# Second cross-attention with two heads side by side on TensorE, and a last choosing of one batch

### Which function is being tuned?

```python
q = (ln @ Wq).reshape(b, m, h, d)                      # h = 8, d = 64
k = jnp.concatenate([k_x, k_l], axis=2)                # 128 + 128 keys
v = jnp.concatenate([v_x, v_l], axis=2)
sim = jnp.einsum('bhid,bhjd->bhij', q, k)
attn = jax.nn.softmax(sim, axis=-1)
out = jnp.einsum('bhij,bhjd->bhid', attn, v)
return out @ Wo
...
x = _layernorm(x + _L1_xattn_ref(ctx_1024, x, ...))
x = _layernorm(x + _L1_ffn_ref(x, ...))                # scores, group mask, top 6, experts
```

### What was edited?

- Four `block_f` of two heads become two `half_f` of four heads. The score matmuls alternate between rows 0 to 63 and rows 64 to 127 of TensorE and write to two banks.
- The exponential reads PSUM on ScalarE, one instruction for each head, with the negated maximum as bias and the row sum accumulated; VectorE multiplies by the reciprocal sum before the transposes.
- The value product keeps values stationary (64 columns) and moves the turned probabilities (128 columns), alternating between column halves; its result is already transposed, so the four transposes of the output in `post_f` fall away.
- The rotated keys are copied from PSUM by ScalarE and no longer by VectorE; the memset of ones goes; `pt` has four buffers and no longer three; `pre_f` has one more pipeline step for each of its four chunks.
- Choosing works on units of 4, 4, 4, 3 and 1 batches; the last unit has buffers of its own.

```diff
+UNITS = ((0, 4), (4, 4), (8, 4), (12, 3), (15, 1))
-        V2 = Slots([alloc(2 * 520) for _ in range(3)])
+        V2 = Slots([alloc(1024) for _ in range(3)])
-        pt = Slots([alloc(512) for _ in range(3)])
+        pt = Slots([alloc(512) for _ in range(4)])
-            c["hkx"] = V(v.tensor_copy, k, bank(bk), w=[h, *kw], free=True)
+            c["hkx"] = A(a.activation, k, bank(bk), ACT.Copy, w=[h, *kw])
...
-        def block_f(g, b, r_):
+        def half_f(g, b, hf):
+            c, f = FB[4 * g + b], F[g]
+            q, keys = f["q"], ((c["kx"], 128, 0), (f["kl"], 512, b * 128))
+            m_, mw = sm.get()
+            got = [ps.get() for _ in range(2)]
+            T.wait(f["hq"], f["hk"], c["hkx"], *got[0][1], *got[1][1])
+            hs = [None, None]
+            for j in range(2):
+                ch = 2 * hf + j
+                for src, (k, step, at) in enumerate(keys):
+                    for rg in range(2):
+                        r64 = slice(64 * rg, 64 * rg + 64)
+                        hs[rg] = mm(bank(got[rg][0])[:, j * 256 + src * 128:j * 256 + src * 128 + 128], q[r64, ch * 512 + b * 128:ch * 512 + b * 128 + 128],
+                                    k[r64, ch * step + at:ch * step + at + 128], True, True, sig=(j == 1 and src == 1))
...
+            for rg in range(2):
+                bk = got[rg][0]
+                hm = V(v.tensor_reduce, m_[:, 2 * rg:2 * rg + 2], view(bank(bk), 0, [[256, 2], [1, 256]]), AX.X, ALU.max, negate=True, w=[hs[rg], *mw], free=True)
+                e, ew = sb.get()
+                for j in range(2):
+                    h = A(a.activation, e[:, j * 256:(j + 1) * 256], bank(bk)[:, j * 256:(j + 1) * 256], ACT.Exp, bias=sbc(m_, 2 * rg + j), accum_out=sbc(m_, 4 + 2 * rg + j), w=[hm, *ew])
+                ps.put(bk, h)
+                es.append((e, h))
+            yield
+            V(v.reciprocal, m_[:, 8:12], m_[:, 4:8], w=[es[1][1]])
+            for rg, (e, _) in enumerate(es):
+                hn = V(v.tensor_tensor, view(e, 0, [[256, 2], [1, 256]]), view(e, 0, [[256, 2], [1, 256]]), view(m_, 8 + 2 * rg, [[1, 2], [0, 256]]), ALU.mult, free=rg > 0)
+                es[rg] = e, hn
+            sm.put(m_, hn)
+            yield
+            turned = []
+            for e, hn in es:
+                bk, bw = ps.get()
+                T.wait(hn, *bw)
+                for i in range(4):
+                    h = tr(bank(bk)[:, i * 128:(i + 1) * 128], e[:, i * 128:(i + 1) * 128], ident, sig=(i == 3))
+                sb.put(e, h)
+                b2, bw = pt.get()
+                h = A(a.activation, b2, bank(bk), ACT.Copy, w=[h, *bw])
+                ps.put(bk, h)
+                turned.append((b2, h))
+            yield
...
+                for src in range(2):
+                    for rg in range(2):
+                        h = mm(bank(bk)[64 * rg:64 * rg + 64, ch * 128:(ch + 1) * 128], vb[:, 512 * src + 64 * (2 * ch + rg):512 * src + 64 * (2 * ch + rg) + 64],
+                               turned[rg][0][:, j * 256 + src * 128:j * 256 + src * 128 + 128], src == 0, src == 1, sig=(j == 1 and src == 1 and rg == 1))
...
+                c["hot"] = A(a.activation, c["ot"], bank(bk), ACT.Copy, w=[h, *tw])
...
         def post_f(g, b):
-            for m in range(4):
-                h = tr(bank(bk)[:, m * 128:(m + 1) * 128], o[:, m * 128:(m + 1) * 128], ident, sig=(m == 3))
-            hot = A(a.activation, ot, bank(bk), ACT.Copy, w=[h, *tw])
-            yield
+            ot, hot = c["ot"], c["hot"]
...
-            if b == 3:
-                yield from choose_f(g, h)
-                yield
+            for u, (c0, nb) in enumerate(UNITS):
+                if c0 + nb == 4 * g + b + 1:
+                    yield from choose_f(u, c0, nb, h)
+                    yield
...
-                blocks = [block_f(g, b, r_) for r_ in range(4)]
-                if last:
-                    blocks.insert(3, post_f(*last))
-                if 4 * g + b < 15:
-                    n = 4 * g + b + 1
-                    blocks.insert(0, keys_f(n // 4, n % 4))
+                blocks = [half_f(g, b, 0), half_f(g, b, 1)]
+                n = 4 * g + b + 1
+                blocks.insert(0, keys_f(n // 4, n % 4) if n < 16 else nothing())
+                blocks.insert(2, post_f(*last) if last else nothing())
```

More of the change, by code:

```diff
@@ L702, in values, with logits @@
             rc.put(rs, c["ho"])
-        def logits(g, name, E, hx):
-            for kc, bk, h in to_feature(lambda b, kc: X[:, (4 * g + b) * 256 + kc * 128:(4 * g + b) * 256 + kc * 128 + 128], [hx]):
-                h = A(a.activation, XT[:, kc * 2048 + g * 512:kc * 2048 + g * 512 + 512], bank(bk), ACT.Copy, w=[h])
+        def logits(c0, nb, name, E, hx):
+            for kc, bk, h in to_feature(lambda b, kc: X[:, (c0 + b) * 256 + kc * 128:(c0 + b) * 256 + kc * 128 + 128], [hx], nb):
+                h = A(a.activation, XT[:, kc * 2048 + c0 * 128:kc * 2048 + (c0 + nb) * 128], bank(bk)[:, 0:128 * nb], ACT.Copy, w=[h])
                 ps.put(bk, h)
@@ L711, in logits @@
             T.wait(h, *bw)
-            for b in range(4):
-                c = 4 * g + b
+            for b in range(nb):
+                c = c0 + b
                 for kc in range(2):
-                    h = mm(bank(bk)[:, b * E:b * E + E], XT[:, kc * 2048 + c * 128:kc * 2048 + c * 128 + 128], wcol(name, kc), kc == 0, kc == 1, sig=(b == 3 and kc == 1))
+                    h = mm(bank(bk)[:, b * E:b * E + E], XT[:, kc * 2048 + c * 128:kc * 2048 + c * 128 + 128], wcol(name, kc), kc == 0, kc == 1, sig=(b == nb - 1 and kc == 1))
             return bk, h
@@ L721, in choose_c @@
             T.wait(h_w[4])
-            bk, h = yield from logits(g, "r0", 16, h_x1[g])
+            bk, h = yield from logits(4 * g, 4, "r0", 16, h_x1[g])
             l3, p3 = view(lg, 64 * g, [[16, 4], [1, 16]]), view(pr, 64 * g, [[16, 4], [1, 16]])
@@ L1223, in build, with chooser @@
         XB = Slots([alloc(6 * ROWX) for _ in range(2)])
[L1224 to L1230, removed]
+        tw6 = alloc(96)
+        def chooser(nb):
+            got = [alloc(n * nb) for n in (32, 32, 32, 4, 16, 16, 4, 8, 8, 6)] + [alloc(96 * nb).bitcast(F16), alloc(8 * nb).bitcast(F16)]
+            return got + [alloc(192 * nb), alloc(32), alloc(nb), alloc(32 * nb), alloc(16 * nb), alloc(7 * nb)]
+        room, last_room = chooser(4), chooser(1)
         tri16, ones16 = alloc(64).bitcast(F16), alloc(64).bitcast(F16)
@@ L1329, in keys_f @@
                     h = mm(bank(bk), lt[:, at + kc * 512 + b * 128:at + kc * 512 + b * 128 + 128], wcol("kv2", kc, 512, 512), kc == 0, kc == 1, sig=(kc == 1))
-                c["hv"] = A(a.activation, view(vb, 520 * src, [[65, 8], [1, 64]]), view(bank(bk), 0, [[64, 8], [1, 64]]), ACT.Copy, w=[h, *vw])
+                c["hv"] = A(a.activation, vb[:, 512 * src:512 * src + 512], bank(bk), ACT.Copy, w=[h, *vw])
                 ps.put(bk, c["hv"])
@@ new lines, in half_f @@
+            if hf:
+                kx.put(c["kx"], *hs)
+                if b == 3:
+                    qT.put(q, *hs)
+                    kl.put(f["kl"], *hs)
+            es = []
+            for rg in range(2):
[6 more added lines that the diff above has]
+                es.append((e, h))
@@ L1368, in block_f @@
             yield
             vb = c["v"]
[L1370 to L1374, removed]
-            for j in range(2):
[L1376 to L1379, removed]
@@ L1380, in block_f @@
-            pt.put(b2, h)
-            if r_ == 3:
-                V2.put(vb, h)
[L1383 to L1390, removed]
@@ L1391, in block_f @@
-            yield
[L1393 to L1400, removed]
+            if not hf:
+                c["pb"], bw = ps.get()
+                T.wait(c["hv"], *bw)
+            bk = c["pb"]
+            T.wait(*[h for _, h in turned])
+            for j in range(2):
+                ch = 2 * hf + j
+                for src in range(2):
+                    for rg in range(2):
+                        h = mm(bank(bk)[64 * rg:64 * rg + 64, ch * 128:(ch + 1) * 128], vb[:, 512 * src + 64 * (2 * ch + rg):512 * src + 64 * (2 * ch + rg) + 64],
+                               turned[rg][0][:, j * 256 + src * 128:j * 256 + src * 128 + 128], src == 0, src == 1, sig=(j == 1 and src == 1 and rg == 1))
@@ new lines, in half_f, with choose_f @@
+            for b2, _ in turned:
+                pt.put(b2, h)
+            if hf:
+                V2.put(vb, h)
+                c["ot"], tw = oT2.get()
+                c["hot"] = A(a.activation, c["ot"], bank(bk), ACT.Copy, w=[h, *tw])
+                ps.put(bk, c["hot"])
+            yield
+        ranked, scored = {}, {}
+        def choose_f(u, c0, nb, hx):
+            sc_, sb_, gs8, gs, cmp_, cmp2, gmask, mx1, mi1, id6, OH6h, OHA, big6, twn, ida, at1, ata, pk = last_room if u == len(UNITS) - 1 else room
+            reuse = 0 < u < len(UNITS) - 1
+            n4, n6 = 4 * nb, 6 * nb
+            if reuse:
```

(100 more changed lines are left out.)

44 lines of the change are left out of this document (6 added, 38 removed).

### Where does the old version spend its time?

The page is one execution under the profiler, slowest core; times in us unless marked ns, Lnnn a source line. Parts: engine busy times, 40 slices in busy tenths (PEclk is TensorE's granted clock), DMA queues, the critical chain, the costliest instruction groups (busy, mean ns, idle before and its releaser), DMA issues.

```text
span 1962.0 us, 30438 instructions
## 1 busy us (share of the span) xinstructions
PE 1653.4 (84%) x11073; PEld 1275.5 (65%) x11073; DVE 942.5 (48%) x2634; ACT 509.4 (26%) x1173; POOL 503.6 (26%) x502
## 2 busy tenths in 40 slices
PE   7568887599999994489979999898984799999977
PEld 4446766399999982255645666666772456888866
DVE  6264665511222127987634466555555211555534
ACT  4102332122122210011112233323331112555530
POOL 1020000111111106122221010605243422566544
PEclk9879998699999996789989999898866755999989
DMA  6855887398888936999990000201014554445456
GB/s 191 226 182 228 319 320 294 135 366 332 330 324 323 329 143 161 219 212 213 216 182 22 1 12 1 76 1 56 21 60 167 197 188 140 141 150 152 149 178 254
DMA packets 174550, 353.67 MB, mean 180 GB/s; under 512 B 12561, under 2 KB 136481, under 8 KB 168129
## 3 DMA queue, kind: packets, MB, share of 16 engines
q1 hardware_dynamic: 153184, 297.72, 49.3%
q0 software_dynamic: 16752, 45.88, 6.7%
q10 hardware_dynamic: 4464, 8.13, 1.4%
HBM read 197.50 MB, written 154.18 MB: 179 GB/s over the span
## 4 chain that ended last, share of the span: by engine, by line
PE 53%; DVE 15%; issue 4%; POOL 4%; DMA 3%; ACT 2%; another core or an unknown queue 1%; DVEq 1%; POOLq 0%; ACTq 0%; SPq 0%
PE bank L139 53%; DVE arena L139 15%; POOL arena L139 3%; ACT arena L139 2%; DMA arena<-in_banka 1%; DMA arena<-ys,arena 1%; DVE arena L126 1%; POOL xs L139 1%; DMA arena<-in_bank 0%; DVEq L125 0%; DMA arena<-in_ctx 0%; DMA arena<-ys 0%; DMA ys<-arena 0%; DMA arena<-xd,arena 0%
## 5 line engine op out<-in xcount | busy, mean ns | idle before, releaser
L139 PE MATMUL bank<-arena 128*128 128x128 f32 (+7 forms) x11073 | 1653.4, 337 | 297.3 <-DVE arena L139 193.3
L139 PEld LDWEIGHTS bank<-arena 128*128 128x128 f32 (+4 forms) x11073 | 1275.5, 183 | 674.8 <-issue 298.4
L139 ACT ACTIVATE arena<-bank 128x512 f32<-128x512 f32 (+3 forms) x652 | 278.6, 453 | 1039.4 <-PE bank L139 937.6
L139 POOL TENSOR_TENSOR arena<-arena 128x512 f32<-128x512 f32 (+4 forms) x140 | 148.6, 1061 | 775.3 <-DVE arena L139 655.5
L139 DVE TENSOR_TENSOR arena<-bank,arena 128x512 f32<-128x512 f32 (+5 forms) x471 | 195.5, 426 | 234.1 <-PE bank L139 99.2
L139 ACT ACTIVATE arena<-bank,arena 128x128 f32<-128x128 f32 (+3 forms) x402 | 162.8, 449 | 230.9 <-PE bank L139 225.6
L139 POOL DMA_INDIRECT ys<-arena x158 | 165.4, 1047 | 189.6 <-ACT arena L139 146.9
L139 DVE COPY arena<-bank 128x256 f32<-128x256 f32 (+3 forms) x173 | 92.2, 543 | 217.7 <-PE bank L139 216.8
L139 DVE TENSOR_SCALAR arena<-bank,arena 128x128 f32<-128x128 f32 (+1 forms) x204 | 65.1, 380 | 273.4 <-PE bank L139 273.4
L139 DVE TENSOR_SCALAR arena<-arena 128x256 f32<-128x256 f32 (+11 forms) x294 | 95.6, 354 | 58.0 <-POOL arena L139 35.6
L139 POOL DMA_INDIRECT arena<-xd,arena x47 | 44.6, 949 | 286.6 <-PE bank L139 257.1
(11 more groups left out here) (21 smaller groups left out, 133.2 us busy)
## 6 DMA issues: line engine op xcount, KB each, us to landing
arena<-in_bank SPq DMA_DIRECT2D x47, 2052.0 KB
xs<-arena SPq DMA_DIRECT2D x32, 2193.0 KB, 31.4
xsa<-arena SPq DMA_DIRECT2D x16, 2193.0 KB, 11.6
arena<-kd SPq DMA_DIRECT2D x16, 1024.0 KB, 10.6
arena<-xs SPq DMA_DIRECT2D x127, 129.0 KB
arena<-ys SPq DMA_DIRECT2D x16, 896.0 KB, 7.1
arena<-in_bank SPq DMA_DIRECT2D x8, 1536.0 KB, 8.9
arena<-in_banka ACTq DMA_DIRECT2D x31, 256.0 KB
```

What stands on the lines that cost most here:

```text
L139: ins = fn(*a, **kw)
```

### What were the times without the change?

| | us |
|---|---|
| median of 3 runs | 1948.26 |
| lowest, highest | 1931.41, 1961.52 |
| the profiled execution, its own time | 1963.82 |
| its span in the trace | 1962.0 |
| PE busy (matmul) | 1653.4 (84%) |
| DVE busy | 942.5 (48%) |
| ACT busy | 509.4 (26%) |
| POOL busy | 503.6 (26%) |

### Faster or slower?

Run time went down by 2.9%.

The kernel after takes 1893.61 us, median of 10 runs (1878.36 to 1895.98), against 1953.66 us for the kernel before (10 runs); the ratio is 0.9709, with a 95% interval of 0.967 to 0.9747. It is faster by 2.9%, 57 us by that ratio. Ratios leave out, as slow, runs over 1.5% above the fastest of their kernel, and medians don't, so that a ratio is not the quotient of two medians. The profiled execution took 1888.28 us, its span is 1886.5 us.

A forecast was written before the change was run, and what follows sets the result against it. The prediction took TensorE to bound the second cross-attention: 94 us of its work leave, 35 us return as waits, and the last choosing saves 6 us. Net 65 us: 1948 - 65 = 1883 us, range 1845 to 1928.

The forecast's parts named there:

- TensorE bounds the second cross-attention: Second cross-attention, up to about 1460 us: PE busy 47 to 49.5 of 50 us, VectorE reaching 37 and ScalarE 18.
- Two side by side cost 70 ns a record, 85 us go: Second cross-attention's scores and value products: two tiles at once take 70 ns a record, 72 us for 1024, removing 85 us.
- 94 us of TensorE work leave, 35 us of them are given back as waits, a batch goes from 25 to 19 us: Second cross-attention: 85 us from matmuls and 9 us from output transposes leave; 35 us return; batch some 25 to 19 us.
- the sum: Attention stage: 94 us of TensorE work removed, less 35 us given back for waits, so 59 us shorter.
- Choosing for one batch at the end instead of four saves 6 us: Last choosing, in the window with PE at 25.4 of 50 us: a shorter VectorE chain saves 6 us.
- The total of 1883 us: Whole kernel: forecast time, 1948 us less a net 65 us; faster by over 2% had chance 0.75.

### Why the total came out as predicted, and the reason did not

The change made the kernel 2.9% faster (ratio 0.9709). The main cause is not the one that the prediction gave. It is that a batch takes four steps of the software pipeline and no longer six: with two heads an item and one half at a time, packing six steps into four took the ratio from 1.0055 to 0.9862, and the attention stage from 409 to 375 us. Two matmuls side by side come second: with all heads of an item in one half, so that nothing could overlap, the kernel took 0.9814 of the time before, against 0.9709 with overlap, 1.0 point or about 20 us. This order of the two holds with the new softmax, the stationary values and the missing transposes in the kernel. In the old kernel the packing alone brought 0.9 points (0.9907), no more than the overlap, so up to a point of the 1.9 belongs to the packing and these new forms together.

- "TensorE bounds the second cross-attention": true before (380 us busy of 414), and only partly after (296 of 343). That is why the last microseconds of TensorE work bring nothing: with the halves issued one after the other TensorE had 24 us more to do and the stage grew by 4 us. The idle time shrank from 47 to 27 us and the granted clock of the stage rose from 0.95 to 0.97.
- "Two side by side cost 70 ns a record, 85 us go" from scores and value products, which took 154 ns a record: the records came to 76 and 71 ns, 82 us went. As a size this was right, an estimate from the first cross-attention, where four quarter tiles run side by side at 34 and 35 ns a record.
- The step that failed is that these 85 us were all booked to the overlap, as 154 ns against 70. One half alone costs 131 ns in the new schedule. The rest of the 154 ns belonged to the old schedule: its bursts of scores were half as long, with some 195 ns at each change to a half tile and back, and its clock was 0.90 and not 0.98. So 22 us of the 82 came with the grouping of four heads and its schedule, of the 60 that the overlap took from these rows only some 20 reached the time, and the prediction never named the number of steps, though the packing of the keys item and the projection with the blocks, alone and in the old kernel, made that kernel 0.9% faster.
- "94 us of TensorE work leave, 35 us of them are given back as waits, a batch goes from 25 to 19 us": in the profiles 84 us left and 13 us came back as more PE idle, so the attention fell by 71 us (414 to 343) where the sum had 59. A batch takes 342.7/16 = 21.4 us. The waits were put too high by some 22 us; TensorE's idle time did grow when the overlap came in (22 to 47 us), but the fewer steps had taken idle time away (40 to 18 us with two heads an item).
- "Choosing for one batch at the end instead of four saves 6 us": the sign was wrong. With choosing in four units of four batches the kernel took 0.9632 of the time before, 0.8 points less than with the last batch split off. The gap from the last projection to the experts' first matmul is 50 us with the split and 30 without. Holding the scatters of the last two choosings back behind the barrier also brought it to 28 us, so the scatters on GpSimd, 1.26 us each, fill it; what that variant did to the time (0.9687) is inside the interval, and in its profile the experts behind the gap took 23 us longer. The prediction looked at the VectorE chain of the choosing and not at what stands in GpSimd's queue ahead of the barrier.
- The new softmax, stationary values and missing transposes, taken with two heads an item and six steps a batch, left the kernel 0.5% slower than before, with the split choosing in it. The split's 0.8 points account for that; what is left is nothing that these runs can tell from zero. With four steps a batch they took the ratio from 0.9907 to 0.9862, the split in it again, an estimated 1.2 points without it; the two intervals overlap.

The total of 1883 against 1893.6 us came out close by luck: an overlap booked too high stood for a saving in steps that was not seen, and an attention 12 us better than the sum stood against a gap 25 us worse than it (19 us longer in place of 6 shorter).

What stays open: whether the steps cost through their hand-overs, through the order in which the packed items now interleave, or through the clock. With two heads an item 22 of the 34 us were PE idle and 12 were busy time, at a mean granted clock of 0.97 instead of 0.94; in the old kernel 5 were idle and 21 busy (0.93 instead of 0.90), though there the profiled executions lay 10 us above and 16 us below the medians of their kernels. Whether longer bursts are worth something is not settled either (0.9862 against 0.9814, intervals overlap).

### What carries over to other kernels?

In a software pipeline of in-order engines, count the steps for a unit of work before you count instructions: try the same items packed into fewer, equal steps, which is a change of a few lines. Two small matmuls side by side halve the busy row but pay only until the engine's gaps take over; when a row's cost per instruction is compared with another's, ask how much of it is the schedule around it. And before work is moved ahead of a barrier, look at the queue of the engine that has to finish it there.

### What did the runs show of the hardware?

Matmuls of two tiles overlap although they are issued one tile after the other, and the second tile's matmuls begin before the first tile's have all started. Starts of 16 score records in the kernel with one row half after the other, in us of its span; the eighth record of the first half is known by its semaphore signal and marked s:

```
1207.403 .616 .728 .840 .951 .957 1208.063 .171 .175 .282 .286s .394 .506 .617 .729 .841s
```

By their spacing of 112 ns, the starts at .957, .171 and .282 belong to the second half, ahead of the last three of the first. The 16 records take 1.44 us, where alternating halves take 0.89 us (1208.569 to 1209.459, in pairs 7 ns apart). The Trainium skill, TensorE: Matmul & The Clock Gate, The mechanism, has matmuls start strictly in program order and pairs on different tiles about 4 ns apart. The trace comes near it on the pairs, with 7 ns, and shows another order of starts, and here the trace decides.

A change between the full array and a half tile has a price of its own. In the same stretch the first score record has 213 ns to the next of its tile and the last 201 ns to the following full-size matmul, where the others have 112. The full-size matmuls around them, 429 ns apart elsewhere, have 522 ns to the first score record and, behind the scores, 534 ns from the first to the second. That is some 195 ns for a change and 390 ns for a visit with its two changes. The Trainium skill, TensorEngine Tiling (Array Packing), Key Properties, says that a change of the tiling mode drains TensorE; these pauses agree with that.

With four heads an item TensorE's granted clock followed its gaps: 0.98 with 22 us idle in the stage (all heads in one half), 0.97 with 27 us idle (halves in turn), 0.95 with 47 us idle (after). A share of the work taken off TensorE came back in this way: the same 791 full-size records of 128, 256 and 512 columns took 213 us at 0.98 and 227 us at 0.95. The sum of the idle time alone doesn't tell the clock: the kernel before had 34 us idle at 0.90.
